# Scan of a Mamba-2 layer: C times B moved to a PSUM bank of its own, heads in halves of 64 stationary columns

### Which function is being tuned?

```python
xBC = silu(conv)
xh, Bmat, Cmat = split(xBC, [256, 320])
dA = dtc * A                                # per head
Lmat = exp(segsum(dA))                      # 128 x 128 per head, lower triangle
xdt = xh * dtc[..., None]
Y_diag = einsum('bcln,bcsn,bhcls,bcshp->bclhp', Cc, Bc, Lmat, xdt)
states = einsum('bcln,bhcl,bclhp->bchpn', Bc, decay_states, xdt)
Y_off = einsum('bcln,bchpn,bhcl->bclhp', Cc, prevs, exp(A_cum))
Y = (Y_diag + Y_off + xh * D[:, None]) * silu(z)     # then RMS norm, two products
```

### Which lines change?

- C times B gets a bank of its own (`b_cb`), in two halves by the parity of the chunk, and VectorE weighs from there. It is a step of its own on TensorE (`product_cb`), and `XH` shrinks from 448 to 320 columns.
- The exponent sums go into the bank of the turned x: each waits for ScalarE to have emptied it of the other. The order of TensorE and ScalarE is changed with it, and the exponential is made two chunks ahead throughout, where it was three.
- Each head's product is made in two halves of 64 stationary columns, for output partitions 0 to 63 and 64 to 127; so is the product of `own_rows`. The state's product uses 64 stationary columns in place of 128, and writes the lower partitions only.

```diff
--- before.py
+++ after.py
@@ -748,7 +748,7 @@
         XC = [mem.sb(f"mb_xbc{u}", P, 3, N) for u in range(2)]
         CT = [mem.sb(f"mb_ct{u}", P, N) for u in range(2)]
         ZS = [mem.sb(f"mb_z{u}", P, T, INNER) for u in range(2)]
-        XH = [mem.sb(f"mb_xh{k}", P, 448) for k in range(3)]
+        XH = [mem.sb(f"mb_xh{k}", P, 320) for k in range(3)]
         ES = [mem.sb(f"mb_seg_exp{k}", P, HEADS, P) for k in range(4)]
         SEG = [mem.sb(f"mb_seg_rows{u}", P, T * P + HEADS * P, dt=F32R) for u in range(2)]
         XDT = [mem.sb(f"mb_xdt{k}", P, INNER) for k in range(2)]
@@ -772,8 +772,9 @@
         HTS = [Halves(mem, f"mb_hts{u}", P, N) for u in range(2)]
         WS = Halves(mem, "mb_in_w", P, 640)
         b_pj = mem.banks("mb_b_proj", 2)
-        b_x, = mem.banks("mb_b_x", 1)
-        b_seg, = mem.banks("mb_b_seg", 1)
+        b_x, = mem.banks("mb_b_x_or_seg", 1)
+        b_seg = b_x
+        b_cb, = mem.banks("mb_b_cb", 1)
         b_cs, = mem.banks("mb_b_cs", 1)
         b_y = mem.banks("mb_b_y", 2)
         b_yt, = mem.banks("mb_b_yt", 1)
@@ -803,9 +804,8 @@
 
         def bank_of(b, k):
 
-            return (*b_pj, b_x, b_seg, b_pj[0])[k] if b == 0 else b_pj[slot(b, k)]
-
-        RAMP = 3
+            return (*b_pj, b_x, b_cb, b_pj[0])[k] if b == 0 else b_pj[slot(b, k)]
+
         LATE = Q - T - 2
 
         def yt_bank(q):
@@ -890,8 +890,7 @@
                         return
                     b, c = place(q)
                     pe.wait_ge(S("seg_rounded"), b + 1)
-                    if q == 0:
-                        pe.wait_ge(S("z_ready"), 1)
+                    pe.wait_ge(S("xh_ready"), max(q + 1, 2))
                     wait(pe, S("seg_exp"), q)
                     pe.matmul(b_seg[:, :], SEG[b % 2][:, c * P:(c + 1) * P], SEG[b % 2][:, T * P:], start=True, stop=False)
                     pe.matmul(b_seg[:, :], m.IDENTR[:, :], m.BELOWR[:, :].unsqueeze(1).broadcast_to([P, HEADS, P]),
@@ -905,12 +904,26 @@
                     u, at = b % 2, slice(c * P, (c + 1) * P)
                     pe.wait_ge(S("xbc_ready"), 3 * b + 3)
                     wait(pe, S("xh_ready"), q)
+                    if q >= 2:
+                        pe.wait_ge(S("seg_exp"), q)
                     for g in range(2):
                         pe.transpose(b_x[:, g * P:(g + 1) * P], XC[u][:, g, at], m.IDENT[:, :])
-                    pe.transpose(b_x[:, 256:384], XC[u][:, 2, at], m.IDENT[:, :])
+                    pe.transpose(b_x[:, 256:384], XC[u][:, 2, at], m.IDENT[:, :]).then_inc(S("x_turned"), 1)
+
+                def product_cb(q):
+
+                    if q >= Q:
+                        return
+                    b, c = place(q)
+                    u, at = b % 2, slice(c * P, (c + 1) * P)
+                    pe.wait_ge(S("xbc_ready"), 3 * b + 1)
                     pe.wait_ge(S(f"c_moved{u}"), 16 * (b // 2 + 1))
-                    pe.matmul(b_x[:, 320:448], XC[u][:, 2, at], CT[u][:, at], start=True, stop=True)\
-                      .then_inc(S("x_turned"), 1)
+                    if q < 2:
+                        pe.wait_ge(S("z_ready"), 1)
+                    else:
+                        pe.wait_ge(S("m_ready"), q)
+                    pe.matmul(b_cb[:, P * (q % 2):P * (q % 2) + P], XC[u][:, 2, at], CT[u][:, at], start=True, stop=True)\
+                      .then_inc(S("cb_product"), 1)
 
                 def outputs(q):
                     b, c = place(q)
@@ -920,7 +933,7 @@
                         wait(pe, S("states_done"), states_before(q))
                         if c == 2:
                             wait(pe, S("own_copied"), b + 1)
-                        pe.matmul(b_cs[:, 0:INNER], XH[q % 3][:, 192:320], XW[q % 2][:, :], start=True, stop=True)\
+                        pe.matmul(b_cs[lower, 0:INNER], XH[q % 3][:, 256:320], XW[q % 2][:, :], start=True, stop=True)\
                           .then_inc(S("state_products"), 1)
                     wait(pe, S("y_summed"), q - 1)
                     if c:
@@ -929,8 +942,9 @@
                                   start=True, stop=True)
                     pe.wait_ge(S("m_ready"), q + 1)
                     for h in range(HEADS):
-                        mm = pe.matmul(bank[:, HD * h:HD * h + HD], ES[q % 4][:, h, :], XDT[q % 2][:, HD * h:HD * h + HD],
-                                       start=True, stop=True)
+                        for rows in (upper, lower):
+                            mm = pe.matmul(bank[rows, HD * h:HD * h + HD], ES[q % 4][:, h, rows],
+                                           XDT[q % 2][:, HD * h:HD * h + HD], start=True, stop=True)
                     mm.then_inc(S("outputs"), 1)
 
                 def turn_y(q):
@@ -967,9 +981,10 @@
                         pe.wait_ge(S("decays"), 3)
                     else:
                         pe.wait_ge(S("states_done"), (T - 1) * b + 2)
-                    for s in range(T):
-                        mm = pe.matmul(b_cs[:, INNER:INNER + OWN], m.L[:, s, t * P:(t + 1) * P],
-                                       m.RT[:, s, k - 1, :], start=(s == 0), stop=(s == T - 1))
+                    for rows in (upper, lower):
+                        for s in range(T):
+                            mm = pe.matmul(b_cs[rows, INNER:INNER + OWN], m.L[:, s, t * P + rows.start:t * P + rows.stop],
+                                           m.RT[:, s, k - 1, :], start=(s == 0), stop=(s == T - 1))
                     mm.then_inc(S("own_product"), 1)
 
                 def turn_cum():
@@ -985,6 +1000,8 @@
                 project(0, 4)
                 project(1, 0)
                 turn_x(0)
+                product_cb(0)
+                product_cb(1)
                 project(1, 1)
                 turn_x(1)
                 own_rows(0)
@@ -994,35 +1011,32 @@
                 project(1, 2)
                 seg(1)
                 turn_x(2)
-                def segs(q):
-                    seg(q + 2 if q <= RAMP else q + 3)
-
                 for q in range(Q + 3):
                     b, c = place(q)
                     if q < Q:
                         outputs(q)
+                    product_cb(q + 2)
                     if c == 1:
                         project(b + 1, 4)
-                    if c == 1:
-                        segs(q)
+                    if c == 2:
+                        turn_x(q + 2)
+                    else:
+                        seg(q + 2)
                     if q >= 3:
                         finish(q - 3)
-                    if c != 1:
-                        segs(q)
                     if c == 0:
                         project(b + 1, 3)
-                    if c != 1:
-                        turn_x(q + 3)
                     if c > 1:
                         project(b + 2, c - 1)
+                    if c == 2:
+                        seg(q + 2)
                     if c == 1 and 0 < b < B:
                         own_rows(b)
                     if 2 <= q < Q + 2:
                         turn_y(q - 2)
-                    if q == RAMP:
-                        seg(q + 3)
                     if c == 1:
                         project(b + 2, 0)
+                    if c != 1:
                         turn_x(q + 3)
 
             @block.scalar
@@ -1082,10 +1096,9 @@
                     act.wait_ge(S("x_turned"), q + 1)
 
                     wait(act, S("x_scaled"), 3 * (q - 2))
-                    wait(act, S("m_ready"), q - 2)
                     if q >= 3:
                         wait(act, S("state_products"), states_before(q - 2))
-                    act.activation(XH[q % 3][:, :], b_x[:, 0:448], ACT.Copy).then_inc(S("xh_ready"), 1)
+                    act.activation(XH[q % 3][:, :], b_x[:, 0:320], ACT.Copy).then_inc(S("xh_ready"), 1)
 
                 def keep_y(q):
                     act.wait_ge(S("y_turned"), q + 1)
@@ -1139,13 +1152,16 @@
                 exp(1)
                 for q in range(Q + 3):
                     b, c = place(q)
+                    if c != 2:
+                        keep_x(q + 2)
                     if q >= 3:
                         keep_y(q - 3)
                     if c == 0:
                         tap(b + 1, 2)
                     elif c > 1:
                         tap(b + 2, c - 2)
-                    keep_x(q + 2)
+                    if c == 2:
+                        keep_x(q + 2)
 
                     if 2 <= q < Q + 2:
                         square(q - 2)
@@ -1154,10 +1170,7 @@
                             gate(b + 1, k)
                         if 0 < b < B:
                             keep_own(b)
-                    if q <= RAMP:
-                        exp(q + 2)
-                    if q >= RAMP:
-                        exp(q + 3)
+                    exp(q + 2)
                     if q == 0:
                         ht_high(2)
                     elif c == 3:
@@ -1258,10 +1271,10 @@
 
                     if q >= Q:
                         return
```

(4 more changed lines are left out.)

### Where does the old version spend its time?

How to read it: one execution, slowest core, us unless ns; L and a number is a source line. 1 busy time by engine, 2 the same in 40 slices (tenths; PEclk the granted TensorE clock), 3 DMA queues, 4 the chain that set the end, 5 groups by cost and what they waited for, 6 DMA issues and landing times. The chain is left out here.

```text
span 688.8 us, 14256 instructions; the slowest of 8 cores (682.4 to 688.8 us)
## 1 busy us (share of the span) xinstructions
PE 601.8 (87%) x4183; PEld 514.0 (75%) x4183; DVE 544.1 (79%) x1566; ACT 460.7 (67%) x944; POOL 396.3 (58%) x553
## 2 busy tenths in 40 slices
PE   2569999999875889999999999999997979987984
PEld 2458898888864778888888888888884657876662
DVE  4356988897867688999999999999977667624896
ACT  1079878888828778888888898888853223305572
POOL 2623544642331468788888888888895633301452
PEclk9989999999976899999999999999998989997898
DMA  7640000000000000000000000000000000000001
GB/s 189 171 104 1 2 2 1 2 2 1 1 1 26 12 2 11 10 12 10 11 12 11 11 11 11 11 11 10 10 1 2 0 1 1 1 0 1 1 1 30
DMA packets 21292, 12.27 MB, mean 18 GB/s; under 512 B 5048, under 2 KB 19360, under 8 KB 21216
## 3 DMA queue, kind: packets, MB, share of 16 engines
q1 hardware_dynamic: 19584, 11.10, 6.4%
q10 hardware_dynamic: 1632, 0.27, 0.2%
HBM read 8.47 MB, written 0.79 MB: 13 GB/s over the span
## 5 line engine op out<-in xcount | busy, mean ns | idle before, releaser
L1252 DVE SCALAR_TENSOR_TENSOR mb_conv<-mb_b_proj,conv_w,mb_conv 128x511 f32<-128x511 f32 (+1 forms) x141 | 104.2, 743 | 6.5 <-ACT mb_conv L1043 3.9
L583 PE MATMUL gat_b_o<-gat_wh,gat_probs_t 128*128 128x128 f32 x512 | 71.1, 283 | 6.2 <-ACT gat_probs_t L675 6.2
L1204 POOL TENSOR_TENSOR mb_y_gated<-mb_y,mb_z 128x256 f32<-128x256 f32 x64 | 53.3, 833 | 34.8 <-DVE mb_y L1307 34.8
L583 PEld LDWEIGHTS gat_b_o<-gat_wh,gat_probs_t 128*128 128x128 f32 x512 | 64.1, 196 | 8.0 <-ACT gat_probs_t L675 7.4
L932 PEld LDWEIGHTS mb_b_y<-mb_xdt,mb_seg_exp 128*128 128x128 f32 x512 | 67.4, 192 | 3.4
L932 PE MATMUL mb_b_y<-mb_xdt,mb_seg_exp 128*128 128x64 f32 x512 | 64.0, 268 | 0.0
L1264 DVE TENSOR_TENSOR mb_seg_exp<-mb_seg_exp,mb_xh 128x512 f32<-128x512 f32 x64 | 55.6, 869 | 5.3 <-ACT mb_seg_exp L1076 5.3
L1183 POOL TENSOR_TENSOR mb_xdt<-mb_xh,dt 128x256 f32<-128x256 f32 x64 | 41.1, 643 | 22.3 <-ACT mb_xh L1088 16.6
L1187 POOL TENSOR_TENSOR mb_xd<-mb_xh,d_wide 128x256 f32<-128x256 f32 x64 | 52.1, 813 | 0.0
L1076 ACT ACTIVATE mb_seg_exp<-mb_b_seg 128x512 f32<-128x512 f32 x64 | 38.3, 599 | 16.9 <-PE mb_b_seg L897 15.9
L1774 ACT ACTIVATE ode_z_turned<-ode_b_z 128x512 f32<-128x512 f32 x16 | 9.6, 598 | 56.1 <-PE ode_b_z L91 56.1
(11 more groups left out here) (340 smaller groups left out, 1952.1 us busy)
## 6 DMA issues: line engine op xcount, KB each, us to landing
X<-in_x SPq DMA_DIRECT2D x16, 256.0 KB, 6.9
mb_ct<-mb_xbc SPq DMA_DIRECT2D x16, 128.0 KB, 2.2
seg_rows_in<-cum_rows SPq DMA_DIRECT2D x128, 2.0 KB
adj<-in_adj SPq DMA_DIRECT2D x4, 256.0 KB, 6.2
w<-in_L_ffn_W SPq DMA_DIRECT2D x2, 512.0 KB
seg_rows_in<-cum_rows SPq DMA_DIRECT2D x64, 4.0 KB
w<-in_L_ffn_Wo SPq DMA_DIRECT2D x1, 512.0 KB
out<-ex_out SPq DMA_DIRECT2D x2, 256.0 KB, 2.3
```

The costliest lines, as they stand in the source:

```text
L583: mm = pe.matmul(b_o[u][:, t * P:(t + 1) * P], PT[t % 2][:, s, :], WH[b % RING][:, s, 0:128], start=(s == 0), stop=(s == T - 1))
L1204: pool.tensor_tensor(YG[q % 2][:, 0:INNER], Y[q % 2][:, :], ZS[b % 2][:, c, :], ALU.mult).then_inc(S("y_ready"), 1)
L1252: op = dve.scalar_tensor_tensor(out=dst, in0=bank_of(b, k)[:, 0:N - back], scalar=m.CW[:, g, 3 - back:4 - back], in1=dst, op0=ALU.mult, op ...
```

### What were the times without the change?

| What | Value |
| --- | --- |
| time, median of 3 runs | 690.73 us (690.72 to 692.6) |
| the profiled execution's own time | 690.53 us |
| its span on the slowest core | 688.8 us |
| TensorE matmuls, busy | 601.8 us (87%) |
| TensorE weight loads, busy | 514.0 us (75%) |
| VectorE busy | 544.1 us (79%) |
| ScalarE busy | 460.7 us (67%) |
| GpSimd busy | 396.3 us (58%) |

### What was predicted before the run?

The prediction took TensorE (48.22 us of matmul records in 50) and VectorE (47.66 us of work) as both near full in the scan. With VectorE's gain mostly coming through, 690.7 less 8.7 gave 682 us, range 668 to 697.

### Did it help?

The edit cost 2.2% of the run time.

The changed kernel takes 705.65 us (median of 4 runs, 703.68 to 709.04) against 690.73 us before: slower by 2.2%, ratio 1.0217 with an interval of 1.0172 to 1.0262. The profiled execution took 709.04 us, its span is 707.3 us. From the first to the last sum of y the scan takes 300.3 us (240.3 to 540.6), where it took 285.2 us (237.1 to 522.3): 15.1 us more, 0.94 us for each of 16 batches. What follows is as long as before (166.7 us, 166.5 us before). The scan begins 3.2 us later in this execution, which is 3.4 us above the median of its kernel; 1.9 us of that were there at the end of the attention, which the change does not touch.

What follows compares the result with a forecast made beforehand.

Steps and rivals of the forecast that it cites:

- I expect few stalls: Shared bank of turned x and exponents: copy and exponential 1.15 us, TensorE's work about 1.5 us, well inside 4.6 us a chunk.
- The gain of VectorE mostly comes through: Weighing from PSUM in the scan: saves 0.145 us a chunk, 9.3 us over 64 chunks; 8.7 us counted.
- Near their present cost, or down by up to half: Heads on TensorE: near present cost if the halves run one after the other, down by up to half if they overlap.
- The rival: TensorE in the scan: pays for 16 head instructions or waits for the shared bank, 0.25 us a chunk, 698 us; slower 0.24.
- VectorE's 9 us: Weighing on VectorE with C times B read from PSUM: 0.145 us less a chunk, 9.3 us over 64 chunks.

### Why was the prediction wrong?

The forecast was 682 us with faster as the likely side; the kernel took 705.65 us, above the range.

**The main cause.** C times B for the chunk after next stands right behind the heads (the four products of each chunk) on TensorE, and it writes a bank from which VectorE weighs the next chunk. TensorE therefore waits there, with all its later work behind it, until that weighing is done, a whole chunk earlier than its own heads need it: 10.7 us idle before this step in the scan, and its weight load starts 0.115 to 0.117 us after the weighing's end in chunk after chunk. Moving this one step to the end of the chunk, with nothing else changed, took the kernel from 705.65 to 692.75 us, so 12.9 of the 14.9 us lost come back with its place. The rest is order as well: with two other steps moved besides (named below) it took 688.52 us, against 690.46 us of the kernel before beside it. The two causes overlap: with those two moves made first (698.14 us), the place of C times B was worth 9.6 us. The Trainium skill, "PSUM — Partial Sum Buffer", PSUM bank collisions raise a hardware error, says why the wait must be there: TensorE writing and another engine reading the same bank and partitions at once is an error, even at other columns. No run here tried it.

**"I expect few stalls" is the step that failed.** The prediction added up the durations of turn, copy, sums and exponential, found them inside the 4.6 us of a chunk, and never asked at which place of TensorE's order each wait stands. It left out the new wait of C times B altogether. For the shared bank it put the cost at nothing: with C times B put back beside the turned x, bank and order kept, the kernel took 693.82 us, 5.9 us more than with the 64 columns alone (687.91 us), with TensorE idle for 9.0 us before it turned y. Here too the waits come from order: in the changed kernel, moving the exponential ahead of a copy, or the sums ahead of a projection, gained about 1 us each (704.32 and 704.64 us, within the spread of the runs), both together 7.5 us (698.14 us), because the update that lets y be turned and the exponential that frees the bank end 0.43 us apart.

**"The gain of VectorE mostly comes through" failed as well.** The saving itself was real: the weighing went from 886 to 681 ns, 0.205 us a chunk where 0.145 was priced, and GpSimd's product beside it from 853 to 615 ns. The Trainium skill, "SBUF — State Buffer", Who interferes with whom, says that a VectorE instruction with two SBUF inputs contends with a GpSimd instruction that reads SBUF; the trace agrees with those two pairs of numbers. But no run shows time bought with it. With C times B and the two other steps moved, the weighing still from PSUM at 677 ns, the kernel took 688.52 us; with the 64 columns alone and the weighing from SBUF at 810 ns it took 687.91 us. With the shared bank kept, C times B at the end of the chunk and weighed from PSUM at 681 ns gave 692.75 us, C times B beside the turned x and weighed from SBUF at 783 ns 693.82 us. The first is 1.1 us less, which the runs hardly tell from nothing, where 0.102 us a chunk would be 6.5. In the kernel with all three steps moved TensorE has 49.62 us of records in 50, so TensorE sets the pace there. The 48.22 us of TensorE's records in 50 us of the scan before, beside 47.66 us of VectorE's work, were a warning: a gain on the second engine can be worth nothing while the first is full. That this is why the gain did not come is argued and not shown, as no run has the weighing from PSUM with the bank of the sums and the order of the kernel before.

**The columns.** "Near their present cost, or down by up to half" held for the heads: 1.00 us before, 0.69 us in halves, so the halves overlap in part. The first of the two was reckoned too low for halves that run one after the other: four loads of 138 ns are 552 ns a head, two of 192 ns are 384. It did not matter, as sixteen loads were over in 0.55 us. Left out was the price of going from 128 to 64 columns and back: gaps of 0.33 and 0.39 us before the loads, so that state, carried state and heads together take 1.89 us where they took 1.87 in the two middle chunks of a batch. In the first chunk, with no carried state, it is 1.11 us where it was 1.43, in the last 1.21 where it was 1.43. The Trainium skill, "TensorEngine Tiling (Array Packing)", Key Properties, says that changing the tiling mode drains TensorE; the gaps agree. On balance the columns alone gave 687.91 us, 0.4% less than the kernel before beside it (690.49 us), and taking them out of the changed kernel left it at 704.07 us.

**The rival**, that TensorE pays for the 16 head instructions or waits for the shared bank, 0.25 us a chunk, had the right side, and the loss is 14.9 us over 64 chunks, 0.23 us. That the size agrees is luck: the 64 columns alone cost nothing (687.91 us), the shared bank beside them 5.9 us, and most of the loss stands before C times B, which the rival did not name. It came out at 698 us because VectorE's 9 us, which never arrived, were taken off it.

### What carries over to other kernels?

When two engines take turns at a bank, look up where in each engine's own order the write stands, not only whether the chain's durations fit the period: a write placed too early ties its engine, and all the work behind the write, to the reader's pace. Move such a step as late as its reader allows before judging the new layout; here one line was worth 12.9 us. And before counting a saving on one engine, ask whether another is as full: here 0.2 us a chunk on VectorE did not show in any run's time.

### What did the runs show of the hardware?

- Sixteen float32 matmul records of 64 stationary and 64 moving columns in two halves took 0.69 us where a product of 128 stationary columns stood ahead of them, eight of 128 stationary columns 1.00 us.
- Passages between 64 and 128 stationary columns left the weight loads idle for 0.17 to 0.39 us in the second chunk shown; with the columns alone that is 10.7 us in 180 ahead of the heads, where at one width it was 2.0.
- Between the end of VectorE's weighing and the start of the weight load that waited for it lie 0.115 to 0.117 us, in 56 chunks of the changed kernel.
- A wait can hide behind another that ends shortly before it: in the changed kernel the turned x waited 1.8 us, and 9.3 us once the wait of 5.6 us ahead of it, whose releaser ended 0.43 us earlier, had gone.
